# Feed-forward units as tiles between the attention rounds, in place of a stage of their own

### What does this kernel compute?

```python
q = hidden_states @ V_Q @ U_Q + bias_q          # k, v alike; qm = q @ M_U, km = M_V @ k
attn = jnp.einsum('bhsr,bhrt->bhst', qm, km) * scale
attn = jax.nn.softmax(attn, axis=-1)
out = jnp.einsum('bhst,bhtd->bhsd', attn, v)
...
w, idx = gate(xt, gate_w, gate_b)               # two of 8 experts for each frame
h1 = jnp.einsum('td,edh->teh', x, W1) + B1
h3 = jnp.einsum('td,edh->teh', x, W3) + B3
g = swiglu(h1 * h3)
return jnp.einsum('tei,eid->ted', g, W2) + B2   # the shared expert alike
```

### What was edited?

The stage `ffn` is gone. A unit becomes tiles in the three slots: H (the first products, two banks), G (the gate products turned) and X (the rows of the next unit turned, in the slot's first bank, and the second product of the unit before, in its second bank). One unit comes every three rounds. For clip m, the shared units lie in the end of section 0 and the start of section 1 of pass m+1, routed units 0 to 6 in section 2 of that pass, and 7 to 9 in section 0 of pass m+2. The projection tiles move from section 2 to section 1, the placing tile R from round 20 to round 7 of section 1, and the gathers on GpSimd stand ahead of `low_rows`. The scatters are split in four parts between the third parts. V is stored in DRAM without its padding (16 of 32 columns) and loaded in pieces of 16 floats. The temporaries hh, th and ga get memory of their own.

```diff
-PREP_AFTER = {14: (0, 1), 18: (2,), 20: (3,)}
-PLACE_AFTER = 20
+PREP_AFTER = {13: (0,), 14: (1,), 18: (2,), 20: (3,)}
+PLACE_AFTER = 7
...
+def net_tiles(section, routed=True, shared=True):
...
+    def unit(k, u, t, y, d):
+        put(inside, k, ("H", u, d))
+        if t is not None or y is not None:
+            put(after, k, ("X", t, y, d))
+
+    if section == 2 and routed:
+        put(after, 3, ("X", SH, None, -1))
+        for r in range(7):
+            unit(5 + 3 * r, SH + r, SH + r + 1, SH + r - 1 if r > 0 else None, -1)
+            if r < 6:
+                put(after, 7 + 3 * r, ("G", SH + r, -1))
+    if section == 0 and routed:
+        put(after, 1, ("G", SH + 6, -2))
+        for r in range(7, 10):
+            unit(3 * r - 19, SH + r, SH + r + 1 if r < 9 else None, SH + r - 1, -2)
+            put(after, 3 * r - 17, ("G", SH + r, -2))
+        put(after, 11, ("X", None, U - 1, -2))
+    if section == 0 and shared:
+        unit(19, 0, None, None, -1)
+        put(after, 21, ("G", 0, -1))
+        unit(22, 1, None, 0, -1)
+    if section == 1 and shared:
+        put(after, 0, ("G", 1, -1))
+        unit(1, 2, None, 1, -1)
+        put(after, 3, ("G", 2, -1))
+        put(after, 4, ("X", None, 2, -1))
+    return inside, after
...
         tiles.append(("A", k) if k < a_tiles else ("M", k) if k == MT_AT and a_tiles > 15 else None)
+        tiles += inside.get(k, [])
         tiles.append(("B", k))
+        tiles += after.get(k, [])
...
-        SECTIONS = (schedule(prep=True), schedule(place=True), schedule(pre=2))
+        S0 = schedule(prep=True, nets=net_tiles(0))
+        S1 = schedule(place=True, pre=2, nets=net_tiles(1))
+        S2 = schedule(nets=net_tiles(2))
...
 # GpSimd, a pass
+            def body(b):
+                if b >= 1:
                     add_attention(b - 1, 2)
                     ffn_norm(b - 1)
+                    if b >= 2:
+                        gather_rows(b - 2)
                     low_rows(b - 1)
-                if b >= 2:
-                    gather_rows(b - 2)
-                if do_ffn:
                     route(b - 1)
                 add_attention(b, 0)
-                if do_pre:
-                    pre_norm(b + 2)
-                if do_ffn:
-                    scatter_rows(b - 1)
+                for part in range(4):
+                    if b >= 1:
+                        scatter_rows(b - 1, part)
+                    if b + 2 < B:
+                        third_part(b + 2, part)
                 add_attention(b, 1)
...
 # ScalarE
+            def net_tile(tile, b, s):
+                if tile[0] == "H":
+                    copy_h1(b + tile[2], tile[1], s)
+                if tile[0] == "G":
+                    copy_ggT(b + tile[2], tile[1], s)
+                if tile[0] == "X" and tile[1] is not None:
+                    copy_rowsT(b + tile[3], tile[1], s)
+                while late and tile[0] != "H":
+                    tanh(*late.pop())
+                if tile[0] == "H":
+                    late.append((b + tile[2], tile[1]))
...
 # VectorE
+            def net_tile(tile, b, s, k):
+                if tile[0] == "H":
+                    close_gate()
+                    swiglu(b + tile[2], tile[1], s)
+                    open_gates.append((b + tile[2], tile[1], k))
+                if tile[0] == "X" and tile[2] is not None:
+                    move_y(b + tile[3], tile[2], s)
+                if tile[0] == "G":
+                    close_gate()
...
 # TensorE
+            def net_tile(tile, b, s):
+                if tile[0] == "H":
+                    m, u = b + tile[2], tile[1]
+                    if u < SH:
+                        held[u] = [expert_of(u, i) for i in range(tiles_of(u))]
+                    first_products(m, u, s, held[u])
+                if tile[0] == "G":
+                    turn_gates(b + tile[2], tile[1], s)
+                if tile[0] == "X":
+                    m, t, y = b + tile[3], tile[1], tile[2]
+                    if t is not None:
+                        turn_rows(m, t, s)
+                    if y is not None:
+                        second_product(m, y, s, held[y])
...
-            body(0, (PLAIN, PLAIN, SECTIONS[2]), (FIRST, 0, 0))
-            body(1)
-            for b in range(2, B - 2):
-                body(b)
+            before = (FIRST, 0, 0)
+            for b in range(B):
+                for g in range(G3):
+                    att(b, g, sections_of(b)[g], before)
+                    before = (sections_of(b)[g], b, g)
```

More of the change, by code:

```diff
@@ L79, in schedule, with last_tiles @@
     return tiles + [None] * (-len(tiles) % 3)
+def last_tiles():
+    d = -2
+    rest = [[("G", SH + 6, d), ("H", SH + 7, d), ("X", SH + 8, SH + 6, d)],
+            [("G", SH + 7, d), ("H", SH + 8, d), ("X", SH + 9, SH + 7, d)],
+            [("G", SH + 8, d), ("H", SH + 9, d), ("X", None, SH + 8, d), ("G", SH + 9, d), ("X", None, SH + 9, d)]]
+    d = -1
+    prep = [("F", 0), ("F", 1), ("F", 2), ("H", 0, d), ("F", 3), ("H", 1, d), ("G", 0, d), ("X", None, 0, d), ("H", 2, d),
+            ("G", 1, d), ("X", None, 1, d), ("G", 2, d), ("X", None, 2, d)]
+    routed = [("R", 0), ("X", SH, None, d)]
+    for u in range(SH, U):
+        t, y = u + 1 if u + 1 < U else None, u - 3 if u - 3 >= SH else None
+        if t is not None or y is not None:
+            routed.append(("X", t, y, d))
+        routed.append(("H", u, d))
+        if u - 2 >= SH:
+            routed.append(("G", u - 2, d))
+    routed += [("X", None, U - 3, d), ("G", U - 2, d), ("X", None, U - 2, d), ("G", U - 1, d), ("X", None, U - 1, d)]
+    return rest + [prep, routed]
 def first_schedule():
@@ L337, in tile_read @@
             if kind == "R":
-                return place_read, b
+                return [(place_read, b)]
+            if kind == "H":
+                return [(hh_ready, U * (b + tile[2]) + k + 1)]
+            if kind == "G":
+                return [(ggT_ready, U * (b + tile[2]) + k + 1)]
+            if kind == "X":
+                m, y = b + tile[3], tile[2]
+                return ([(rowsT_ready, (U - SH) * m + k - SH + 1)] if k is not None else []) + (
+                    [(yt_moved, U * m + y + 1)] if y is not None else [])
@@ L352, in rows_of, with in_slot, last_from @@
             return TP if u < SH else TT
-        def in_slot(tiles):
-            return [(tile, p % 3) for p, tile in enumerate(tiles) if tile is not None]
+        def in_slot(tiles, start=0):
+            return [(tile, (p + start) % 3) for p, tile in enumerate(tiles) if tile is not None]
+        def last_from(i):
+            return sum(len(part) for part in LAST[:i])
         block = ctx.enter_context(nc.Block())
@@ L460, in load_rows, with load_rows_rest, store_rows @@
                 load_chunk(m, 1)
[L462 to L474, removed]
+            def load_rows_rest(m, c):
+                sp.wait_ge(rows_turned, (U - SH) * m + c + 1)
+                load_chunk(m, c)
+            def store_rows(m, r):
+                u, n = SH + r, 2 * r
+                w = min(2, NT - n)
+                sp.wait_ge(yt_moved, U * m + u + 1)
+                dst = ys_dram[m % 2][TT * n:TT * (n + w), :].rearrange("(t p) e -> p t e", p=TT)
+                sp.dma_start(dst, ybuf[:, n:n + w, :]).then_inc(yt_stored, 16)
             def store_y(m):
@@ L511, in _ @@
             store_v(0)
+            sp.wait_ge(setup_pool, 2)
             for g in range(G3):
@@ L517, in _ @@
             store_v(1)
-            body(0, do_ffn=False)
-            body(1)
-            for b in range(2, B - 3):
+            for b in range(B):
                 body(b)
[L522 to L526, removed]
+            for r in range(6, 10):
+                store_rows(B - 2, r)
             load_rows(B - 1)
-            load_rows_rest(B - 1)
-            store_rows(B - 1)
+            load_rows_rest(B - 1, 2)
+            load_rows_rest(B - 1, 3)
             store_y(B - 2)
+            for r in range(10):
+                store_rows(B - 1, r)
             store_y(B - 1)
@@ L613, in pre_norm, with third_part @@
                 ins.then_inc(ln1_ready, 1)
[L615 to L619, removed]
+            def third_part(m, t):
+                rows = 128 if t % 2 == 0 else E - 128
+                pool.wait_ge(part2_ready, 4 * m + t + 1)
+                P_.tensor_tensor(parts[0:rows, t, 2, :], rest[0:rows, t % 2, :], parts[0:rows, t, 1, :], op=SUB).then_inc(parts_ready, 1)
             def fold(dst, src, n):
@@ L682, in low_rows, with scatter_rows @@
                 P_.tensor_tensor(xrow[:, :, 320:384], hn2[:, :, 128:E], xrow[:, :, 256:320], op=SUB).then_inc(rows_lo, 1)
[L684 to L694, removed]
+            def scatter_rows(m, part):
+                if part == 0:
+                    pool.wait_ge(dest_ready, m + 1)
+                    pool.wait_ge(rows_lo, m + 1)
+                    if m < 2:
+                        pool.wait_ge(rows_zeroed, 16 * 8)
```

(92 more changed lines are left out.)

386 lines of the change are left out of this document (172 added, 214 removed).

### Where does the old version spend its time?

How to read it: one execution, slowest core, us unless ns; L and a number is a source line. 1 busy time by engine, 2 the same in 40 slices (tenths; PEclk the granted TensorE clock), 3 DMA queues, 4 the chain that set the end, 5 groups by cost and what they waited for, 6 DMA issues and landing times.

```text
span 3230.2 us, 56875 instructions
## 1 busy us (share of the span) xinstructions
PE 2781.1 (86%) x20625; PEld 1583.1 (49%) x20625; DVE 1935.4 (60%) x3916; ACT 1691.2 (52%) x2547; POOL 1177.2 (36%) x1528
## 2 busy tenths in 40 slices
PE   4867989898998989898998989899998989898924
PEld 2534445545454544545464554545454554545513
DVE  3324766666667575666667565666657575676433
ACT  1113665656565565656465564656565564656612
POOL 2162124351606253250705244160615244243362
PEclk8676999989898998989798898999799998999967
DMA  6325233333342523333342432343342432342212
GB/s 173 116 74 127 56 82 102 86 84 97 80 118 44 140 63 102 85 91 92 78 119 49 125 79 74 104 100 91 73 121 53 133 71 77 95 104 65 67 44 89
DMA packets 271500, 292.62 MB, mean 91 GB/s; under 512 B 67712, under 2 KB 251376, under 8 KB 269232
## 3 DMA queue, kind: packets, MB, share of 16 engines
q1 hardware_dynamic: 223934, 232.98, 27.0%
q0 software_dynamic: 46400, 55.54, 6.9%
q10 hardware_dynamic: 898, 0.47, 0.1%
HBM read 163.64 MB, written 123.95 MB: 89 GB/s over the span
## 4 chain that ended last, share of the span: by engine, by line
PE 54%; DVE 19%; ACT 9%; issue 7%; DMA 4%; POOL 4%; SPq 2%; POOLq 0%; ACTq 0%; DVEq 0%
PE ps L1342 48%; DVE negm L1107 8%; ACT big L899 3%; DMA hx<-xs_scratch 2%; DVE st L1053 2%; PE ps L1429 2%; ACT hx L857 1%; PE ps L1604 1%; ACT rest L810 1%; PE ps L1524 1%; DVE hB L1274 1%; DVE h0t L1274 1%; ACT parts L829 1%; DVE xA L1237 1%; PE ps L1635 1%
## 5 line engine op out<-in xcount | busy, mean ns | idle before, releaser
L1107 DVE TENSOR_REDUCE negm<-ps 125x1 f32<-125x750 f32 x1152 | 1064.4, 934 | 656.2 <-PE ps L1342 645.8
L899 ACT ACTIVATE big<-ps 125x750 f32<-125x750 f32 x1152 | 904.7, 793 | 788.8 <-PE ps L1342 783.7
L1342 PE MATMUL ps<-qs,ks 99*125 99x375 bf16 x2304 | 664.3, 373 | 102.1 <-DVE negm L1107 94.1
L1342 PE MATMUL ps<-ks,qs 96*125 96x375 bf16 x2304 | 638.2, 362 | 94.6 <-ACT big L899 61.5
L1342 PE MATMUL ps<-big,V 125*32 125x188 f32 (+1 forms) x9216 | 636.9, 359 | 2.7
L1342 PEld LDWEIGHTS ps<-qs,ks 99*125 99x125 bf16 x2304 | 245.1, 145 | 471.9 <-DVE negm L1107 230.7
L1342 PEld LDWEIGHTS ps<-ks,qs 96*125 96x125 bf16 x2304 | 312.1, 150 | 262.9 <-ACT big L899 99.5
L593 POOL TENSOR_TENSOR h0t<-h0t,onrm 125x384 f32<-125x384 f32 x48 | 49.6, 1032 | 1023.7 <-DVE onrm L1138 1023.5
L1342 PEld LDWEIGHTS ps<-big,V 125*32 125x32 f32 x9216 | 203.0, 113 | 338.9 <-issue 330.5
L692 POOL DMA_INDIRECT xs_scratch<-hx,dest x192 | 230.7, 1202 | 214.9 <-DVE share L1196 161.2
L700 POOL DMA_INDIRECT parts<-ys_scratch,dest x192 | 243.1, 1266 | 103.0 <-issue 56.7
(11 more groups left out here) (225 smaller groups left out, 3716.4 us busy)
## 6 DMA issues: line engine op xcount, KB each, us to landing
hx<-xs_scratch SPq DMA_DIRECT2D x48, 768.0 KB, 10.3
ys_scratch<-parts SPq DMA_DIRECT2D x144, 192.0 KB, 1.9
qs<-qk_scratch SPq DMA_DIRECT2D x288, 93.8 KB, 4.2
ks<-qk_scratch SPq DMA_DIRECT2D x288, 93.8 KB, 5.0
qk_scratch<-parts SPq DMA_DIRECT2D x32, 562.5 KB, 4.8
v_scratch<-vtmp SPq DMA_DIRECT2D x16, 1125.0 KB
V<-v_scratch SPq DMA_DIRECT2D x48, 375.0 KB
h_scratch<-h0t SPq DMA_DIRECT2D x16, 562.5 KB
```

The source lines that it names most:

```text
L899: nc.scalar.activation(halves(probs[:, i % 2, h, :]), slot(s, TP), ACT.Exp).then_inc(exp_done, 1)
L1107: V_.tensor_reduce(negm[:, n:n + 1], slot(s, TP), axis=AX.XY, op=MAX, negate=True).then_inc(max_done, 1)
L1342: return nc.tensor.matmul(o, l, r, start=start, stop=stop)
```

### What were the times without the change?

| | before |
|---|---|
| median of 3 runs | 3237.31 us (3228.77 to 3254.28) |
| profiled execution | 3231.93 us, span 3230.2 us |
| TensorE matmul busy | 2781.1 us (86%) |
| VectorE busy | 1935.4 us (60%) |
| ScalarE busy | 1691.2 us (52%) |
| GpSimd busy | 1177.2 us (36%) |
| chain that ended last | PE 54%, DVE 19%, ACT 9%, issue 7% |

### Faster or slower?

New time over old: 1.0179, so slower.

With the units as tiles the kernel took 3297.94 us (median of four runs, 3281.30 to 3316.34), beside 3239.23 us for the kernel before, measured alongside (four runs, 3228.77 to 3254.28). The ratio is 1.0179, with a 95% interval of 1.0108 to 1.0250: slower by 1 to 2.5%. The prediction of 3050 us, and its range up to 3190 us, missed on the wrong side. The profiled execution took 3316.34 us (span 3314.6), the longest of the four.

The account below looks back on a forecast made before the run. The prediction took TensorE's matmul stream to set the end where the change acts. From 3237 us it took 110 for gaps, 55 for clock and 20 for the tail, giving 3052 us; it predicted 3050 us, range 2900 to 3190 us.

Parts of the forecast that it names:

- Half of TensorE's gaps, 110 us, is won: In the fourteen passes with a feed-forward stage, mixing units into attention rounds fills half of TensorE's 223 us of gaps: 110 us.
- The clock gives a quarter of its loss back, 55 us: Fewer idle stretches keep TensorE's clock up, winning a quarter, 55 us, of at most 223 us at full clock.
- GpSimd's routing makes the placing tile wait: Slower side: TensorE waits 17 us at the placing tile in 14 passes, about 3290 us; slower by over 1%: 0.12.
- The tail loses most of one stage, 20 us: The 190 us tail, with 85 us of TensorE work, loses most of one feed-forward stage, about 20 us.

### Why was the prediction wrong?

**The main cause.** A feed-forward unit costs more among the attention rounds than in a stage of its own, and the plain rounds it was put between had next to no idle time to pay for it. A section of 24 rounds without units takes 32.5 us at full clock, with TensorE busy for 31.06 us; with seven units it takes 59.7 us, with 54.03 us busy. So a unit adds (59.7 - 32.5) / 7 = 3.9 us, 3.3 of them busy, where the stage gave one every 2.94 us. In the twelve steady passes, 2 to 13, the better clock paid for that (2189.6 us before, 2184.3 after). At the end, in the last two passes with attention and the tail (all that stands behind them), nothing did: 442.0 us became 517.2 in the profiled execution. These 75 us are the loss. That execution was the longest of four (3316 us, median 3298), and the lower clock of pass 14, below, is not in every run.

**"Half of TensorE's gaps, 110 us, is won": failed, and it is the step that made the forecast wrong.** It took the difference between a long stretch's length and TensorE's busy time, 223 us, as time that other work can fill. None of it was won: in the twelve passes this difference was 195.9 us before and 219.8 after. Plain rounds already ran at TensorE's pace, 31.06 of 32.5 us. One stretch of 5 us in which VectorE was full and TensorE had 3.85 us stood for all the rounds. Where TensorE did wait, a reader was late (in the twelve passes before it stood 83.4 us for row maxima and 68.5 for exponentials), and a unit needs the same readers. VectorE's and ScalarE's mean load (64% and 58% over the passes with a stage) said nothing about it: around one unit, VectorE stood idle for 1.86 us and ScalarE for 2.19 while TensorE made the unit's first products, and then VectorE had so much at once that TensorE waited 1.06 us for the next row maximum.

The runs bear that out. With VectorE's unit work cut to 8 of its 96 or 192 columns, the twelve passes took 2100.5 us, 84 less; to cut ScalarE's as well added nothing (2102.4). With the next unit's rows moved ahead of the first products, so that more unit work stands together, the kernel took 3514.16 us, 8.8% more than the one before; up to 120 of the 204 us that its twelve passes lost are a lower clock. How much the narrow VectorE would win in the kernel before was not run; there the cut operations lie in a stage in which TensorE is busy 36.96 of 40 us, so by an estimate from these rows it could win 12 x 3 = 36 us at most, apart from the clock. The waits that the profile names are only a part of the higher price: those for row maxima grew from 83.4 to 105.2 us in the twelve passes and fell to 63.6 with VectorE's part cut. That its queue sets the rest too is taken from the 84 us, not read from a wait.

**"The clock gives a quarter of its loss back, 55 us": right in direction.** TensorE ran at either 2.4 or 1.2 GHz. Over the whole kernel the granted clock was 0.876 to 0.894 in seven runs of the kernel before and 0.900 to 0.916 in the four of the kernel after. Summed from the granted clock, the time at 1.2 GHz in the twelve passes fell from 413 to 215 us. At twice the speed those 198 us are worth 99 us at most. A rough balance, as an estimate: the seven units of each section 2 cost 0.95 us more apiece, 12 x 7 x 0.95 = 80 us, and 16 us went into waits of the placing tile; that leaves 3 us, and 5 were measured. It leaves out the other six units of a pass, and the 20 us between single profiles, so that it comes out so closely is luck; it shows that the price of the units is large enough to spend what the clock gave.

**"GpSimd's routing makes the placing tile wait" was the named way to a slower kernel, 17 us in each of 14 passes: a real cost, and much smaller.** In the twelve passes the placing tile (the tile on TensorE that needs GpSimd's ranking) waited 16.2 us in all. The gathers are worth more than that: with two gathers of twelve the passes took 2132.5 us, 52 less, up to 27 of them by less time at 1.2 GHz (160 us in place of 215). The forecast's time for this side (3290 us) came close to what was measured by chance; its mechanism gives these 52 us, about a quarter of the 17 x 14 = 238 us that it was added up from. The way itself was as it had been put: GpSimd stood 209 us in 15 waits ahead of its gathers until the units' results were stored (46 us in one wait before), and in the twelve passes of the kernel before the placing tile waited for GpSimd not once. VectorE's queue and the gathers are two causes side by side: together they were worth 139 us, alone 84 and 52.

**"The tail loses most of one stage, 20 us": failed.** Nine units fewer stand in it (17 instead of 26), at 2.94 us some 26 us, and it lost 2.5 us (193.8 to 191.3). GpSimd's first gather came 36.0 us behind the last addition of attention, instead of 12.8 us, since it now stood behind rows that ScalarE wrote late; with those rows written early it was 23.3 us and the tail took 180.0. And units left there came every 4.47 us (from 3258 us on) instead of 2.94.

**Not seen at all: the last pass got units where it had none.** The prediction took work out of the tail without putting it down where it went. Pass 15 took up 12 units (nine of the tail's, and three by which the whole order comes later) and grew by 54.9 us (96.9 to 151.8), 4.6 us for each, of which about 1 us is the lower clock (0.91 against 0.98); its section 2 alone went from 21.0 to 52.0 us with six of them:

```profile
3015.40:3036.40 21.00, 20.75 (x232) 9.14 (x236) 0.93 (x3) 17.69 (x25) 14.37 (x13) 1.00 0.33 90
```

That is the kernel before: no row maxima are left in this section (VectorE busy 0.93 us), and TensorE is busy 20.75 of 21.00 us. No idle time was to be had there. The kernel after:

```profile
3071.30:3123.30 52.00, 45.23 (x394) 24.79 (x394) 13.48 (x38) 31.95 (x51) 1.68 (x2) 0.90 0.23 73
```

Of the 31 us that the section grew by, 5 are the lower clock and 4.3 a wait for the rows of the next unit from DRAM; the other 22 are 3.6 us for each unit. Row maxima can't be late here, and VectorE is busy for 13.48 of 52.00 us, so its queue is not the reason in this section; what holds a unit above 2.94 us here stays open.

Pass 14 has 13 units in either kernel and grew by 22.8 us. That lies in its section 1, which took 36.5 us before and 60.1 after, at a granted clock of 1.00 and 0.61. The same stretch was slow in three more of the kernels made from this one (58.7 to 61.8 us at 0.62 to 0.67: two gathers, all readers narrowed, the expert numbers loaded first), but with the last pass's high rows written early it took 43.5 us at 0.92 and the whole pass 158.1 us; what decides it stays open.

So the 75 us are made up of 22.8 (pass 14, clock), 54.9 (pass 15) and -2.5 (tail).

**What stays open.** With VectorE and ScalarE both narrowed, a unit of section 2 still cost (56.4 - 32.5) / 7 = 3.4 us, by the mean over the twelve passes: the 0.5 us above the stage's price is put down to the order of tiles in the three slots, which is argued and not shown. A fourth slot was not tried, nor was ScalarE's part cut alone, nor either edit in the kernel before.

### What carries over to other kernels?

Before units are mixed into another stream to fill its gaps, measure the plain stream by itself in a stretch without extra work: if TensorE is busy 31 of 32.5 us there, nothing is to be filled, and a difference of length and busy time over a long stretch doesn't show it. Price a unit where it will stand, with the queue of each engine that reads it in order, and not by the engines' mean load. When work leaves a tail, follow it to the pass that takes it, and look there, and at whoever in the tail now waits for something that used to be done earlier.

### What did the runs show of the hardware?

- Register loads on TensorE's queue held up its matmuls in the tail: two loads of expert numbers (0.30 us each, at 3261.13 and 3261.77) and the checks of their range took from 3261.13 to 3262.37, 1.24 us, right ahead of a unit's first products, and TensorE stood idle for 0.74 us. With the loads ahead of the second product the idle time was gone, and a unit took 3.56 us instead of 4.47. The Trainium skill ("DMA: Bandwidth & Descriptors", section "Latency and other measured facts") gives about 600 ns as the floor of a `tensor_load`, without saying from which memory; these loads read a table in SBUF in 0.30 us, and here the measurement decides.
- The clock fell while TensorE was busy most of the time. In section 1 of pass 14 it was busy for 7.98 of 10 us at a granted clock of 1.00. In the next 10 us, in which rounds waited 1.16 and 0.93 us for row maxima, the granted clock went from 1.00 to 0.50 about halfway (0.76 in the mean). It then stayed at 1.2 GHz to the end of the section, although TensorE was busy almost throughout, and a round took about 2.2 us; at 2.4 GHz a plain round takes about 1.2 us.

```profile
2850.00:2860.00 10.00, 7.98 (x63) 4.38 (x64) 7.40 (x10) 4.37 (x8) 8.81 (x21) 1.00 0.92 136
2860.00:2870.00 10.00, 7.88 (x48) 4.50 (x52) 9.90 (x21) 3.53 (x6) 8.83 (x19) 0.76 0.16 16
...
2880.00:2890.00 10.00, 10.00 (x59) 4.06 (x57) 4.49 (x5) 3.71 (x5) 7.87 (x8) 0.50 0.34 90
```
